# Neighbourhood attention on one core: exponentials, normalisation, values and projection one turn further behind the scores

**Trace summary.** One profiled execution on the slowest core, in us unless ns is written; L12 is line 12 of the kernel. 1 busy time (PEld: TensorE's weight loads), 2 busy tenths in 40 slices (PEclk: granted clock), 3 DMA queues, 4 the chain that ended last, 5 costly groups with the idle time before them and its releaser, 6 DMA issues.

```text
span 1585.7 us, 60317 instructions
## 1 busy us (share of the span) xinstructions
PE 1285.4 (81%) x26320; PEld 1163.7 (73%) x26320; DVE 1021.9 (64%) x2361; ACT 893.2 (56%) x1950; POOL 758.1 (48%) x728
## 2 busy tenths in 40 slices
PE   3673999999999899999999997595777777773593
PEld 1563899998999899988999997384665666663483
DVE  3851977869778779778598773165566656552164
ACT  1541667667666667665776762252677666451351
POOL 2376675757775767767767732202500020202155
PEclk9897899999999999999999998697789768675797
DMA  5788115121243222261211113611322221211400
GB/s 173 119 285 259 49 55 107 51 65 51 59 97 67 57 60 57 57 117 48 66 40 52 50 28 123 191 34 47 92 57 72 60 79 52 78 47 53 158 25 28
DMA packets 216203, 129.44 MB, mean 82 GB/s; under 512 B 129506, under 2 KB 197673, under 8 KB 214644
## 3 DMA queue, kind: packets, MB, share of 16 engines
q1 hardware_dynamic: 192644, 77.87, 19.2%
q0 software_dynamic: 23296, 47.71, 10.5%
HBM read 86.90 MB, written 48.21 MB: 85 GB/s over the span
## 4 chain that ended last, share of the span: by engine, by line
PE 65%; issue 11%; DVE 8%; SPq 7%; ACT 4%; DMA 2%; POOL 2%; POOLq 0%; DVEq 0%; ACTq 0%
PE S L1443 20%; PE LK L1454 19%; PE S L1573 4%; SPq L522 3%; PE PX L1424 2%; PE PX L1586 2%; PE S L1632 2%; POOL xbuf L626 2%; PE OF L1586 1%; PE OF L1416 1%; ACT arena L1354 1%; PE VX L1618 1%; PE RT L1664 1%; SPq L524 1%; SPq L462 1%
## 5 line engine op out<-in xcount | busy, mean ns | idle before, releaser
L639 POOL DMA_INDIRECT weights<-grid,rank x576 | 606.1, 1052 | 293.8 <-issue 171.9
L1443 PE MATMUL S<-arena 32*32 32x96 f32 x16512 | 390.5, 248 | 45.0 <-issue 25.7
L1443 PEld LDWEIGHTS S<-arena 32*32 32x32 f32 x16512 | 359.7, 108 | 68.1 <-issue 38.6
L1454 PE MATMUL LK<-arena 128*128 128x128 f32 x3072 | 352.2, 275 | 3.5 <-issue 1.9
L1454 PEld LDWEIGHTS LK<-arena 128*128 128x128 f32 x3072 | 348.0, 192 | 5.2 <-issue 2.1
L1210 ACT ACTIVATE arena<-S 128x480 f32<-128x480 f32 (+1 forms) x432 | 233.2, 563 | 113.0 <-PE S L1443 109.6
L626 POOL DMA_INDIRECT xbuf<-pay,slots x64 | 64.4, 1006 | 297.5 <-DVE rs_m L877 128.9
L1191 ACT ACTIVATE arena<-arena 128x1280 f32<-128x1280 f32 x96 | 129.0, 1343 | 43.7 <-DVE arena L828 43.7
L1199 ACT ACTIVATE arena<-arena,small 128x640 f32<-128x640 f32 x192 | 150.3, 853 | 0.0
L828 DVE TENSOR_TENSOR arena<-small,PX 128x1280 f32<-128x1280 f32 x96 | 147.6, 1579 | 0.0
L841 DVE TENSOR_TENSOR arena<-arena 128x640 f32<-128x640 f32 x96 | 83.7, 872 | 53.8 <-ACT arena L1195 51.9
(11 more groups left out here) (223 smaller groups left out, 1988.5 us busy)
## 6 DMA issues: line engine op xcount, KB each, us to landing
arena<-vpad SPq DMA_DIRECT2D x320, 40.0 KB
grid<-pay SPq DMA_DIRECT2D x4, 2592.0 KB
weights<-grid,rank POOLq DMA_INDIRECT x576
grid<-vdr SPq DMA_DIRECT2D x64, 128.0 KB, 3.7
xbuf<-first_row SPq DMA_DIRECT2D x1, 5330.0 KB, 58.8
arena<-xbuf SPq DMA_DIRECT2D x8, 650.0 KB, 8.8
vdr<-arena SPq DMA_DIRECT2D x32, 128.0 KB, 1.8
arena<-vdr SPq DMA_DIRECT2D x32, 128.0 KB
```

Of the source, the lines that this page charges most:

```text
L639: pool.indirect_dma_start(out=slabs[m % RING][:, k * PATCH:(k + 1) * PATCH], out_offset=None, in_=grid[0:(t // TB + 1) * GS * PATCHES, :], ...
L1443: ins = pe.matmul(S1[k % 3][i, (t - t0) * n:(t - t0 + 1) * n], left[h][i, t - a, :], right[h][i, t - a, :, :].rearrange("p s x -> p (s x)" ...
L1454: ins = pe.matmul(LK[:, (u % 4) * P:(u % 4 + 1) * P], vblk[s][:, x_, :], lane[:, x_, :], start=(x_ == 0), stop=(x_ == W - 1))
```

**Starting point.**

| what | value |
|---|---|
| time, median of 3 runs (lowest, highest) | 1593.7 us (1587.66, 1598.31) |
| profiled execution: its time, its span | 1587.51 us, 1585.7 us |
| mean granted TensorE clock | 0.892 |
| busy share of the span, TensorE / VectorE / ScalarE / GpSimd | 81% / 64% / 56% / 48% |
| matmuls of the scores, first and last start | 1116.1 us, 1410.5 us |

**Computes.**

```python
x = x + L0_conv(ln_c(x))              # deformable convolution
t = t + L0_ffn(ln_t(t))               # 8 experts, top-1 routing
x = x + L1_conv(ln_c(x))              # attention in a 7x7 window, 8 heads of 16
t = t + L1_ffn(ln_t(t))               # 8 experts, top-1 routing

# L1_conv, for each of 4 x 32 x 32 places:
attn = softmax(q . k_nb + bias)       # over the 49 neighbours
out = (attn . v_nb) @ Wproj + bproj
```

**Modification.** Exponentials, normalisation, transposition, values and projection move one turn back relative to the scores. Within a turn TensorE now begins with the transposition (it began with the scores) and ends with the values (the projection came last); ScalarE evicts the values between the two halves of the exponentials (it did so behind both). The normalisation counts on a semaphore of its own. The weights and the softmax sums have three buffers, the windows of v are loaded one turn later, and the loop has one turn more. The routing steps of a finished image follow one turn later too. The hunk that resets the new semaphore at the start is left out.

```diff
@@ -291,8 +291,7 @@
 
         part, at = carve(V0)
         qbd = [part(NB * BAND).rearrange("p (j h q) -> p j h q", j=NB, h=2) for _ in range(2)]
-        at[0] += 2 * NB * (P - BAND)
-        prob = [part(NB * KK).rearrange("p (j k) -> p j k", j=NB) for _ in range(2)]
+        prob = [part(NB * KK).rearrange("p (j k) -> p j k", j=NB) for _ in range(3)]
         OT = [part(2 * P).rearrange("p (h q) -> p h q", h=2) for _ in range(2)]
         at[0] += 2 * (NH - 2) * P
         assert at[0] <= E * ET * ROW0 + 2 * CAPACITY
@@ -303,7 +302,7 @@
         xn_q = [part(D) for _ in range(2)]
         xt_q = [part(P) for _ in range(2)]
         vt = [part(D) for _ in range(2)]
-        soft = [part(4 * NB).rearrange("p (a j) -> p a j", a=4) for _ in range(2)]
+        soft = [part(4 * NB).rearrange("p (a j) -> p a j", a=4) for _ in range(3)]
         assert at[0] <= R0
         part, at = carve(R0)
         yg = part(NT * D).rearrange("p (t d) -> p t d", t=NT)
@@ -394,7 +393,7 @@
         xq_v, xq_s, xq_t = Steps(sem("xq_v"), "xn"), Steps(sem("xq_s"), "xT"), Steps(sem("xq_t"), "xT")
         qkv_v, qkv_s, qkv_t = Steps(sem("qkv_v"), "v"), Steps(sem("qkv_s"), "q k"), Steps(sem("qkv_t"), "qkv")
         qb_v = Steps(sem("qb_v"), "qbd")
-        at_v = Steps(sem("at_v"), "s0 max0 s1 max1 rsum norm")
+        at_v, nm_v = Steps(sem("at_v"), "s0 max0 s1 max1"), Steps(sem("nm_v"), "rsum norm")
         at_s = Steps(sem("at_s"), "neg0 exp0 neg1 exp1")
         sc_t = Steps(sem("sc_t"), "s0 s1")
         pt_t, pt_s = Steps(sem("pt_t"), "p0 p1"), Steps(sem("pt_s"), "p0 p1")
@@ -406,7 +405,7 @@
 
         FIRST = -4
         LAST = LAST_OF[B - 1] + 1 + REST[0]
-        CFIRST, CLAST = -5, NT + 10
+        CFIRST, CLAST = -5, NT + 11
 
         def tail_at(u):
 
@@ -417,7 +416,7 @@
 
         def tail_in(i):
 
-            b, k = divmod(i - (TB + 2), TB)
+            b, k = divmod(i - (TB + 3), TB)
             return (b, k) if 0 <= b < B and k <= REST[1] else None
 
         @block.sync
@@ -588,10 +587,10 @@
             for i in range(CFIRST, CLAST):
                 if 0 <= i + 2 < NT:
                     store_v(i + 2)
-                if 0 <= i + 1 < NT:
-                    load_window(i + 1, min(i + 2, NT - 1))
-                if i >= 2 and (i - 2) % TB == TB - 1 and i - 2 < NT:
-                    t = i - 2
+                if 0 <= i < NT:
+                    load_window(i, min(i + 1, NT - 1))
+                if i >= 3 and (i - 3) % TB == TB - 1 and i - 3 < NT:
+                    t = i - 3
                     sp.wait_ge(*ap_v.done("add", t))
                     sp.dma_start(yv[:, t - TB + 1:t + 1, :], X[:, t - TB + 1:t + 1, :]).then_inc(x_out, 16)
 
@@ -1092,7 +1091,7 @@
 
             def attend(part, t):
                 d, s = at_v.done, at_v.step
-                pb, sf = prob[t % 2], soft[t % 2]
+                pb, sf = prob[t % 3], soft[t % 3]
                 if part == "spread":
                     v.wait_ge(*qkv_s.done("q", t))
                     v.wait_ge(*sc_t.done("s1", t - 2))
@@ -1102,7 +1101,8 @@
                 if part == "scores":
                     row = 0 if t % TB == 0 else 2 if t % TB == TB - 1 else 1
                     bt = bias[:, row, :, :]
-                    v.wait_ge(*pt_t.done("p1", t - 2))
+                    if t >= 3:
+                        v.wait_ge(*pt_t.done("p1", t - 3))
                     for k, blocks in enumerate((((0, 1, 0), (1, 4, 1)), ((4, 7, 1), (7, 8, 2)))):
                         v.wait_ge(*sc_t.done(f"s{k}", t))
                         for j0, j1, kind in blocks:
@@ -1117,10 +1117,10 @@
                             .then_inc(*s(f"max{k}"))
                 if part == "weights":
                     v.wait_ge(*at_s.done("exp1", t))
-                    v.reciprocal(sf[:, 3, :], sf[:, 2, :]).then_inc(*s("rsum"))
-                    v.wait_ge(*d("rsum", t))
+                    v.reciprocal(sf[:, 3, :], sf[:, 2, :]).then_inc(*nm_v.step("rsum"))
+                    v.wait_ge(*nm_v.done("rsum", t))
                     v.tensor_tensor(pb, pb, sf[:, 3, :].unsqueeze(2).to_broadcast([P, NB, KK]), ALU.mult)\
-                        .then_inc(*s("norm"))
+                        .then_inc(*nm_v.step("norm"))
                 if part == "project":
                     d, s = ap_v.done, ap_v.step
                     v.wait_ge(*ap_t.done("proj", t))
@@ -1141,8 +1141,8 @@
                     attend("spread", i + 1)
                 if 0 <= i < NT:
                     attend("scores", i)
-                if 0 <= i - 2 < NT:
-                    attend("project", i - 2)
+                if 0 <= i - 3 < NT:
+                    attend("project", i - 3)
                 if (i + 5) % 4 == 0 and i + 5 < NT:
                     ahead("add", (i + 5) // 4)
                 if (i + 4) % 4 == 0 and 0 <= i + 4 < NT:
@@ -1151,8 +1151,8 @@
                     qkv("xn", i + 4)
                 if 0 <= i + 2 < NT:
                     qkv("v", i + 2)
-                if 0 <= i < NT:
-                    attend("weights", i)
+                if 0 <= i - 1 < NT:
+                    attend("weights", i - 1)
                 if tail is not None and tail[1] >= 5:
                     route(1, *tail)
 
@@ -1362,18 +1362,18 @@
                 tail = tail_in(i)
                 if tail is not None and tail[1] == 0:
                     route(1, *tail)
-                if 0 <= i - 1 < NT:
-                    attend("turn", i - 1)
+                if 0 <= i - 2 < NT:
+                    attend("turn", i - 2)
                 if 0 <= i + 3 < NT:
                     qkv("turn", i + 3)
-                if 0 <= i < NT:
-                    attend("exp", i, 0)
+                if 0 <= i - 1 < NT:
+                    attend("exp", i - 1, 0)
                 if 0 <= i + 2 < NT:
                     qkv("project", i + 2)
-                if 0 <= i < NT:
-                    attend("exp", i, 1)
+                if 0 <= i - 2 < NT:
+                    attend("values", i - 2)
                 if 0 <= i - 1 < NT:
-                    attend("values", i - 1)
+                    attend("exp", i - 1, 1)
                 if (i + 5) % 4 == 0 and i + 5 < NT:
                     ahead((i + 5) // 4)
                 if tail is not None and tail[1] > 0:
@@ -1636,13 +1636,13 @@
                         if j % 4 == 3:
                             ins.then_inc(*sc_t.step(f"s{j // 4}"))
                 if part == "turn":
-                    pe.wait_ge(*at_v.done("norm", t))
+                    pe.wait_ge(*nm_v.done("norm", t))
                     for j in range(NB):
                         if j == 0:
                             pe.wait_ge(*ov_s.done("o", t - 1))
                         if j == 4:
                             pe.wait_ge(*pt_s.done("p1", t - 1))
-                        ins = pe.transpose(PB[j // 4][0:KK, (j % 4) * P:(j % 4 + 1) * P], prob[t % 2][:, j, :],
+                        ins = pe.transpose(PB[j // 4][0:KK, (j % 4) * P:(j % 4 + 1) * P], prob[t % 3][:, j, :],
                                            ident[:, :])
                         if j % 4 == 3:
                             ins.then_inc(*pt_t.step(f"p{j // 4}"))
```

More of the change, by code:

```diff
@@ L677, in _ @@
         def _(v):
-            for s in (gi_v, gs_v, gd_v, setup, meas_v, vx_v, vp_v, pl_v, px_v, un_v, pj_v, *rt_v, *ex_v, pre_v, xq_v, qkv_v, qb_v, at_v, ap_v):
+            for s in (gi_v, gs_v, gd_v, setup, meas_v, vx_v, vp_v, pl_v, px_v, un_v, pj_v, *rt_v, *ex_v, pre_v, xq_v, qkv_v, qb_v, at_v, nm_v, ap_v):
                 s.begin(v)
```

**Outcome.** The kernel now needs 3.3% more time.

The changed kernel takes 1644.55 us (median of 4 runs, 1641.9 to 1647.73) against 1592.47 us: a ratio of 1.0326, 95% interval 1.0284 to 1.0369, slower by 52 us.

What follows compares the result with a forecast made beforehand. The prediction took a repeating attention chain, now including TensorE's scores, as the bound: 1.7 us more in each of 32 turns, 54, plus about 9 for filling, 63 us slower: 1,657 us, range 1,622 to 1,692.

Steps and rivals of the forecast that it cites:

- the ring: Attention stage: exponentials, normalisation, transposition, eviction, next exponentials repeat; the change relabels this loop without opening it; fast turn 7.2 us, mean 9.2.
- the scores move into the ring: Attention turn on TensorE: scores, which overlapped the exponentials, now stand in the repeating chain with the rest; no separate size.
- The new ring: Attention turn: TensorE's whole turn 6.5 us, then values' eviction, half the exponentials, normalisation and handovers 3.5: 10.0 us.
- The increase per turn: Attention stage: a turn takes 10.3 to 11.3 us, say 10.9, so 1.7 us more in each of 32, 54 us.
- the 0.3 us a turn that was added for a table load: ScalarE: every fourth turn a 1.28 us table load now delays the first exponentials, 0.3 us a turn at most.
- The prediction's argument for an unchanged time: Routing and look-ahead vanish in TensorE's new wait, clock rises, turn stays 9.2 us: about 1,595 us; within 1%, chance 0.08.
- The clock: TensorE in attention: share falls to about 65%; at granted 0.72 its work would take 7.5 us, a turn 11.
- The extra turn: Attention loop: one more turn of filling, costing about 9 us.

**Why the prediction was right, and where its terms were off.**

Main cause: the change made the transposition of the weights, which waits for the normalisation, the first step of TensorE's turn, ahead of the scores and of the transposition of the next rows. Because TensorE takes its list in order, both wait with it. ScalarE copies those rows before it begins the exponentials, and evicts the values between their two halves, so the exponentials wait behind the scores, although they belong to the tile before. ScalarE waited 48.1 us for the rows between 1140 and 1400 us, where it had not waited for them before. A clean turn (one without heavy routing or look-ahead) grew from 7.2 to 10.2 us, and the kernel from 1592.47 to 1644.55 us. Putting the transposition of the weights back behind the scores, with the rest of the change kept, gave 1576.62 us; moving it to the front in the unchanged kernel, alone, gave 1647.94 us. So the order is the cause; how much of the loss is waiting in line and how much is the lower clock that came with it was not separated (below).

- The prediction said that the change does not open the ring of exponentials, normalisation, transposition, eviction and next exponentials. For that ring it held: consumers and producer moved back together. With the distance kept and both lists in their old order the kernel took 1588.36 us, a ratio of 0.9986 with an interval across 1. But in the clean turn before that was read here it was not the ring that ended last. That one ran through TensorE's projections, values and output projection and through VectorE's addition of the result, which stands ahead of the normalisation in VectorE's list: between 1140 and 1400 us VectorE waited 63.0 us for the output projection and 9.7 us for the exponentials. In the changed kernel the two waits were 2.3 and 41.7 us. The prediction missed this; it did little harm, because the two rings were nearly of one length, 0.13 us apart at 1173 us.
- That the scores move into the ring held, and is shown by the two moves of the one step. The rows of the changed kernel agree: the transposition waited 78.3 us for the normalisation between 1140 and 1400 us, where it had waited 12.4, and TensorE stood idle for 111.3 us of the stage instead of 70.5 while its busy time rose by only 5.7.
- The new ring was described as TensorE's whole turn, then the eviction of the values, half the exponentials and the normalisation, 6.5 and 3.5 us. The chain shows this way in a turn at the end of the stage, where no rows are left to be turned (10.1 us). In the clean turn of 10.25 us at 1206.97 us it leaves TensorE behind the scores and the transposition of the next rows, after 4.4 us, and runs through ScalarE's own list (copy of the rows, all eight exponentials, q, k, values) and VectorE's normalisation, 5.8 us. That the forecast 10.0 us agrees with the measured 10.2 is in part luck. Moving the eviction of the values back behind the exponentials gave 1625.69 us, some 19 us less; over half of what the turns gained by it lies in the last three, where that eviction alone had held the exponentials back.
- The increase per turn was put at 1.7 us, 54 in 32 turns; the 31 distances between normalisations grew from 292.1 to 340.7 us, 1.57 each and 48.6 in all. The mean hides two kinds of turns: clean ones grew by 3.0 us, and the eight turns with the heaviest routing went from 100.8 to 96.6 us in all. Turns with look-ahead and table loads lie between (9.1 and 9.6 us became 11.4 and 10.2 in one group of four); the 0.3 us a turn that was added for a table load was hardly a new cost, since such loads stood ahead of the exponentials before (9 of 1.28 us between 1140 and 1400 us, 8 in the changed kernel). The prediction's argument for an unchanged time was that routing and look-ahead vanish in TensorE's new wait. In part they did, but not enough to outweigh the clean turns.
- The clock was expected to fall to 0.72 with TensorE's share, which would have made TensorE's whole turn 7.5 us. The share did fall, to 67%, but the mean granted clock of the stage stayed at 0.79, and TensorE's work of the clean turn read here took 6.8 us. So the term did not come about as it was put. Where the low clock fell did change, and that is not small: transposition and scores, which now stand in the ring, took 136 us in the 32 turns, against 109 before; the scores ran in their 1.60 us of full clock in 19 of 32 turns before and in one afterwards (summed from the timelines).
- The extra turn was put at 9 us and is the term that was most mis-sized. From the first expert matmul (1011.8 us before, 1014.6 after) to the first normalisation (1125.0, 1132.2) the changed kernel is 4.4 us longer, and from the last normalisation to the end it is 1.5 us shorter: 2.9 us together. That is about half of the difference between the forecast of 63 us and the measured 52; the other half is 54 against 48.6 us in the turns.

Two things stay open. How much of the 3.0 us of a clean turn is the lower clock of transposition and scores at its beginning was not isolated: at full clock they took 1.08 and 1.60 us in other turns, in the slow one 1.94 and 2.26, so up to about 1.5 us, half of the increase, by that comparison; ten filling transpositions per turn did not hold the clock, and no other filling was tried. And why the kernel with only the transposition put back (1576.62 us) is faster than the one with both lists put back (1588.36 us) is not fully shown. They differ in the places of the output projection and of the values' eviction. With the output projection earlier, VectorE's addition waited 7.6 us for it between 1140 and 1400 us; with the old order 64.3 us, and the chain of a clean turn ran through it again. But clean turns last 7.4 and 7.2 us, so this does not account for the whole. Nor was it run what the change costs with only the transposition of the next rows moved ahead of the scores.

**What to carry to other kernels.**

When a loop is spread over engines that each take their list in order, ask of every step that waits what stands behind it on the same engine, and put work that is ready ahead of it. Moving a whole group of steps to a later turn adds no slack inside the group: here it changed the time by a ratio of 0.9986 when the lists kept their order. Look for the second link as well: an engine that uses nothing of the delayed work can still wait for it, because a step ahead of its own work does. An order can cost 50 us with TensorE's busy time in the stage nearly unchanged (224 and 230 us).

**What the runs showed of the hardware.**

Behind a gap in its work TensorE was granted the lower clock, and the full one again within the same turn. Windows of the changed kernel, around the turn whose chain is shown above (columns: window, its length, busy time of the engines, granted clock, DMA share, GB/s):

```profile
1203.50:1208.00 4.50, 0.00 (x0) 0.00 (x0) 1.36 (x4) 3.17 (x17) 0.00 (x0) 0.99 0.19 50
1208.00:1211.20 3.20, 3.18 (x40) 2.80 (x44) 0.30 (x1) 1.20 (x2) 0.00 (x0) 0.50 0.31 83
1211.20:1214.90 3.70, 3.64 (x117) 3.01 (x109) 3.18 (x11) 2.41 (x13) 0.00 (x0) 0.98 0.01 2
```

TensorE had nothing to do for 4.50 us; then it was granted 0.50 (1.2 GHz) for the transposition and the first part of the scores, and 0.98 (2.4 GHz nearly throughout) for the end of the scores and the projections and values behind them. The idle window itself shows 0.99, so a stage's mean that takes in such gaps says little about the clock at which the work was done: it was 0.79 before and after, while transposition and scores took 109 and 136 us. The Trainium skill, "TensorE: Matmul & The Clock Gate", Part 1, says that "the default state is throttled, and activity releases the throttle". The second and third windows agree, with 0.50 and then 0.98; the 0.99 of the idle window does not show the throttled state while nothing runs.
